# The first half of the output projection between two pairs of score products, with the masks, the C product and the softmax inverses of VectorE reordered to follow

### What is the reference?

```python
q = jnp.einsum('bsd,hed->bhse', x, W_Q)
k = jnp.einsum('bsd,hed->bhse', x, W_K)
v = jnp.einsum('bsd,hed->bhse', x, W_V)
scores = jnp.einsum('bhse,bhme->bhsm', q, k) * scale
scores = jnp.where(causal, jnp.float32(-1000000000.0), scores)
pattern = jax.nn.softmax(scores, axis=-1)
z = jnp.einsum('bhsm,bhme->bhse', pattern, v)
out = jnp.einsum('bhse,hde->bsd', z, W_O)
...
def step(state, inp):              # selective scan, independent of the attention until the gating
    d, b, c, u = inp
    dA = jnp.exp(d[..., None] * A)
    state = state * dA + (d * u)[..., None] * b[:, None, :]
    y = jnp.einsum('bdn,bn->bd', state, c)
    return (state, y)
...
x = _layernorm(x + _L0_attn_ref(x, ...), axis=-1)
x = _layernorm(x + _L0_xattn_ref(ctx_1024, x, ...), axis=-1)
x = _layernorm(x + _L0_ffn_ref(x, ...), axis=-1)
```

### Which lines change?

In TensorE's program the first half of a head's output projection (4 token tiles, 12 matmuls) moves from behind all four score products to between those of batches 0 and 1 and those of batches 2 and 3. In VectorE's program the C product moves from behind the four masks to between the first two and the last two; the inverses of batches 0 and 1 stay ahead of the scan step, and those of batches 2 and 3 move behind it. The first pair keeps its order on VectorE, and so does the last head. ScalarE's and GpSimd's programs are the same as before. No work is added or left out.

```diff
--- before.py
+++ after.py
@@ -1154,9 +1154,9 @@
                 dve.tensor_tensor_reduce(prob[:, b, P:], bank(g)[:, P:3 * P], mask[:, :], 1.0, 3.0e38, ALU.add, ALU.min,
                                          smin[:, b, 1:2]).then_inc(bank_read, 1)
 
-            def row_inverses(n):
-
-                for b in range(BATCH):
+            def row_inverses(n, b0=0, b1=BATCH):
+
+                for b in range(b0, b1):
                     dve.wait_ge(exp_done, 8 * n + 2 * b + 2)
                     dve.reciprocal(sinv[:, b, :], ssum[:, b, :]).then_inc(inv_done, 1)
 
@@ -1247,6 +1247,8 @@
                             lo_qk(z_lo, z_hi, gb + z + c, hbase + hz + c, c)
                     if nxt:
                         for b in range(BATCH):
+                            if b == BATCH // 2 and not first:
+                                times_c(s + 1, j + 1, loads)
                             mask_scores(b, gb + S_U + b, base + S_U + b + 1)
                     if a == 15:
                         route_top(0)
@@ -1254,18 +1256,18 @@
                         scan(1, j + 1)
                         times_c(s + 1, j + 1, loads)
                     elif not first:
-                        times_c(s + 1, j + 1, loads)
+                        row_inverses(2 * p + i + 1, 0, 2)
                         if i == 1:
-                            row_inverses(2 * p + i + 1)
                             scan(0, j + 2)
+                            row_inverses(2 * p + i + 1, 2, BATCH)
                             for t in range(2):
                                 lo_v(t, PRE_UNITS + V_U + t, PRE_HI + PAIR_HI * p + 20 + t)
                             times_c(2, j + 2, 32 * (p + 1))
                         else:
-                            row_inverses(2 * p + i + 1)
                             if a == 14:
                                 lo_x2(0)
                             scan(0, j + 2)
+                            row_inverses(2 * p + i + 1, 2, BATCH)
                     if a == 0:
                         softplus_quad(0, 2)
                         softplus_quad(0, 3)
@@ -1653,9 +1655,10 @@
                         pe.wait_ge(bank_read, before + z + c if nxt else before + pt + 2 * c + 5)
                         context(gb + z + c, i, c, half is not None)
                     if nxt:
-                        for b in range(BATCH):
+                        for b in range(BATCH // 2):
                             pe.wait_ge(bank_read, before + S_U + b)
                             scores(gb + S_U + b, b)
+                        pe.wait_ge(bank_read, before + S_U + 2)
                     else:
                         gate_up(0, 0)
                         pe.wait_ge(bank_read, before + z + 5)
@@ -1664,6 +1667,10 @@
                     pe.wait_ge(wo_s, WO_NEED[a] if tail else a + 1)
 
                     out_projection(here, 0 if half is None else half, 0, False)
+                    if nxt:
+                        for b in range(BATCH // 2, BATCH):
+                            pe.wait_ge(bank_read, before + S_U + b)
+                            scores(gb + S_U + b, b)
                     if tail and a == 14:
                         turn_x2(0)
                 if not last:
```

### What did one profiled run look like?

One profiled execution on the slowest core, in us unless ns is written; L12 is line 12 of the kernel. 1 busy time (PEld: TensorE's weight loads), 2 busy tenths in 40 slices (PEclk: granted clock), 3 DMA queues, 4 the chain that ended last, 5 costly groups with the idle time before them and its releaser, 6 DMA issues.

```text
span 615.4 us, 10501 instructions
## 1 busy us (share of the span) xinstructions
PE 569.5 (93%) x3592; PEld 498.9 (81%) x3592; DVE 441.7 (72%) x830; ACT 378.3 (61%) x882; POOL 426.2 (69%) x364
## 2 busy tenths in 40 slices
PE   6898899999999999999989896799999999999995
PEld 4657887988989889888878774678888888888884
DVE  2858989999899798998999888754444444444545
ACT  4799689868888678776997935275443232323223
POOL 3916866786788859974464897667996766676763
PEclk9999899999999999999999999989999999999998
DMA  6052355645766675665474564256443434333421
GB/s 245 1 153 63 86 154 104 170 96 145 166 136 149 144 162 138 158 143 129 99 208 88 147 157 128 87 154 183 154 149 86 120 112 115 109 108 95 118 68 68
DMA packets 40265, 78.40 MB, mean 127 GB/s; under 512 B 4532, under 2 KB 13116, under 8 KB 40092
## 3 DMA queue, kind: packets, MB, share of 16 engines
q1 hardware_dynamic: 34864, 60.11, 34.2%
q0 software_dynamic: 4736, 16.78, 14.1%
q10 hardware_dynamic: 620, 0.94, 0.7%
HBM read 58.94 MB, written 2.10 MB: 99 GB/s over the span
## 4 chain that ended last, share of the span: by engine, by line
PE 52%; DVE 20%; ACT 15%; issue 5%; POOL 4%; DMA 2%; SPq 0%; ACTq 0%; DVEq 0%; POOLq 0%
PE ring L1498 12%; PE ring L1500 12%; PE ring L1499 12%; DVE state L1166 6%; PE acc L1498 5%; PE acc L1499 5%; PE acc L1500 5%; DVE stage L1174 3%; ACT prob L799 2%; DVE pT_lo L1110 2%; ACT prob L808 2%; ACT prob L797 2%; DVE z_lo L1110 2%; ACT prob L806 1%; POOL dbu L481 1%
## 5 line engine op out<-in xcount | busy, mean ns | idle before, releaser
L1392 DVE TENSOR_TENSOR over_v_hi<-over_pT_hi,ring 128x512 f32<-128x512 f32 x56 | 38.4, 685 | 101.8 <-PE ring L1500 93.8
L514 POOL TENSOR_TENSOR dbu<-dtu,bc 128x1024 f32<-128x1024 f32 x32 | 82.5, 2579 | 22.9 <-DVE state L1166 19.3
L1498 PE MATMUL ring<-xT_hi,wqk_hi 128*128 128x512 f32 x208 | 84.1, 404 | 8.2 <-DVE over_v_hi L1392 3.9
L1002 ACT ACTIVATE over_pT_hi<-ring 128x512 f32<-128x512 f32 x56 | 33.4, 598 | 85.4 <-PE ring L1500 83.6
L1499 PE MATMUL ring<-xT_lo,wqk_hi 128*128 128x512 f32 x208 | 81.9, 394 | 0.0
L1500 PE MATMUL ring<-xT_hi,wqk_lo 128*128 128x512 f32 x208 | 81.8, 393 | 0.0
L1166 DVE TENSOR_TENSOR_SCAN state<-da,dbu 128x1024 f32<-128x1024 f32 x31 | 77.6, 2504 | 0.9 <-ACT da L814 0.9
L1405 DVE TENSOR_TENSOR over_v_hi<-over_v_hi,over_v_lo 128x512 f32<-128x512 f32 x54 | 60.0, 1114 | 12.9 <-DMA over_v_lo<-w_blocks 7.4
L1498 PE MATMUL ring<-xT_hi,over_u 128*128 128x512 f32 x144 | 57.3, 398 | 4.3 <-DVE v_lo L1110 1.7
L674 POOL TENSOR_TENSOR q_lo<-over_v_hi,q_hi 128x512 fp32r<-128x512 f32 x28 | 36.7, 1316 | 32.7 <-ACT q_hi L1009 32.7
L1174 DVE TENSOR_TENSOR stage<-state,bc 128x1024 f32<-128x1024 f32 x32 | 57.2, 1787 | 0.1
(11 more groups left out here) (229 smaller groups left out, 1984.1 us busy)
## 6 DMA issues: line engine op xcount, KB each, us to landing
bc<-bc_dram SPq DMA_DIRECT2D x64, 256.0 KB, 4.5
y<-stage POOLq DMA_DIRECT2D x31, 512.0 KB, 6.9
over_v_lo<-w_blocks SPq DMA_DIRECT2D x16, 512.0 KB
over_v_lo<-w_blocks SPq DMA_DIRECT2D x22, 256.0 KB
wqk_raw<-in_wqk SPq DMA_DIRECT2D x18, 256.0 KB, 4.0
wv_raw<-in_wf SPq DMA_DIRECT2D x14, 256.0 KB, 2.8
wqk_raw<-in_wf SPq DMA_DIRECT2D x14, 256.0 KB, 2.7
dt<-in_wf SPq DMA_DIRECT2D x12, 256.0 KB, 2.8
```

Of the source, the lines that this page charges most:

```text
L514: pool.tensor_tensor(dbu[:, s % 2, :].rearrange("p (m t) -> p m t", t=CH), dtu[:, :, half * CH:(half + 1) * CH], b_all[:, s, :].unsqueeze( ...
L1392: dve.tensor_tensor(hid[:, s], silu_g[:, s], bank(3 + 2 * c), ALU.mult).then_inc(hid_d, 1)
L1498: pe.matmul(dst, lhs[0], rhs[0], start=start and n == 0, stop=False, skip_group_check=True)
```

### How long did it take before?

| what | value |
|---|---|
| time, median of 3 runs | 622.42 us (619.44 to 623.82) |
| profiled execution, its own time | 617.5 us |
| its span | 615.4 us |
| TensorE matmul busy | 569.5 us (93%) |
| VectorE busy | 441.7 us (72%) |
| ScalarE busy | 378.3 us (61%) |
| GpSimd busy | 426.2 us (69%) |
| chain that ended last, by engine | PE 52%, DVE 20%, ACT 15%, issue 5%, POOL 4%, DMA 2% |

### What did the forecast say?

It took the path through VectorE and ScalarE to bound first heads of pairs, TensorE mostly second heads. From 622.4 us it added 6.3 for later scaling, took back 1 for VectorE's vanished waits: 627.7, predicted as 627.5 us, range 620 to 632.

### Did it help?

The edit cost 3.5% of the run time.

| | before | after |
|---|---|---|
| time, median | 619.44 us (617.3 to 623.82, 5 runs) | 641.19 us (639.18 to 643.25, 5 runs) |
| ratio after / before | | 1.0346, 95% interval 1.0309 to 1.0383 |
| profiled execution: time, span | 617.5 us, 615.4 us | 641.19 us, 639.2 us |
| mean granted clock of TensorE, profiled execution | 0.992 | 0.970 |
| scan L1166, mean of one | 2504 ns | 2752 ns |

The account below looks back on a forecast made before the run.

Parts of the forecast that it names:

- Step 1: First heads of a pair: C product ahead of the masks of batches 2 and 3 starts scaling 0.7 to 1.1 us later.
- Step 2: On VectorE, inverses of batches 2 and 3 behind the scan end before ScalarE wants them; no delay counted.
- Step 3: Seven first heads of pairs, each delayed 0.7 to 1.1 us, make 5 to 8 us in all.
- Step 4: TensorE's output projection move alone should buy little: the projection awaits the same low part, the last score product ends as before.

### Why was the prediction wrong?

The prediction was 627.5 us, range 620 to 632, with "within 1%" as the likeliest outcome; that is 5.1 us above the 622.4 us from which it started. The time is 641.19 us, 3.5% above before. The direction of the delay was right, its sum was too small by a factor of about four.

**The main cause.** The C product stands in front of the masks of batches 2 and 3. Done alone in the old kernel, this one move gave 637.08 us against 617.91 us, a ratio of 1.0306, where the whole change gives 1.0346. Behind it ScalarE starts the last two batches' exponentials later and scales the probabilities later, VectorE makes the low parts of the queries later, and TensorE waits at the transposes, which need both. With the C product moved alone its idle time there went from 4.5 to 12.8 us, with the whole change to 15.6 us; of these, 1.8, 5.0 and 7.6 us are put down to the scaled probabilities and 2.4, 7.5 and 7.6 us to the low parts of the queries. About half of the loss in time comes through the granted clock, as told below.

**Step 1, the path through masks, exponentials, inverses and scaling: the right path, mis-sized.** In a first head of a pair the prediction had scaling start 1.1 us later with a C product of 2.38 us, 0.7 us with one of 1.53 us. In the head from which it was read the product then took 1.92 us, and scaling started 0.68 us later, 5.39 us instead of 4.71 us behind the first mask. ScalarE stood idle for 1.08 us between batch 1 and batch 2. But the prediction took the lengths of the C product over from before. Moved ahead by two masks, the product overlaps more of GpSimd's B product: in one head it began 1.22 us instead of 0.12 us ahead of the B product's end and took 2.30 us instead of 1.21 us. Over the 13 heads its mean rose from 1.46 to 2.03 us. So the seven first heads were delayed by 0.68 to 2.24 us, together 8.5 us where the sum had 6.3 us, and the six second heads, for which it had nothing, by 0.7 to 1.6 us each.

**Step 2, that the inverses behind the scan end before ScalarE wants them: wrong in the changed kernel.** The prediction gave no length for the scan; with one of 2.3 us, as most are, it would have held in the same head by our estimate (inverses done at about 229.0 us, ScalarE free for them at 230.2 us). There the scan took 4.43 us and the second pair of scalings waited 0.88 us for its inverses. The transposes waited 2.12 us: the 0.56 us of before, 0.68 us of later exponentials and these 0.88 us. The scans' mean rose from 2504 to 2752 ns, 7.7 us over all 31. So what VectorE no longer waited for the last exponentials (6.6 us between 60 and 370 us) is about what its scans got longer by; the prediction had counted 1 us of it as a gain. Alone in the old kernel, though, the split of the inverses cost only 0.9%, and with all inverses put back ahead of the scan the changed kernel still took 637.19 us: a side cause. The low parts of the queries stand behind the scan in either order.

**Step 3, the sum of 5 to 8 us over seven heads: mis-sized.** TensorE's idle time, from 13 us on, rose by 9.7 us, from 33.5 to 43.2 us. The seven waits for scaled probabilities that the prediction read as seven first heads lie in six heads, and six of them are under 0.2 us. Second heads of pairs lose as well: in the one behind the head above, the queries waited 1.14 us for a low part of the values, which stood behind another scan of 4.44 us.

**Step 4, that TensorE's move alone should buy little: only half of it.** It bought nothing, but it also costs: alone it gave 629.2 us, a ratio of 1.0187. The sum had no term for it. On top of the C product's move it added nothing that can be seen: the two together, with the inverses as before, gave 1.0311, the C product alone 1.0306. The last scores now come behind 12 matmuls of the output projection, and the last masks and exponentials behind them; TensorE's waits for scaled probabilities went from 1.8 us in 8 to 4.9 us in 14 waits.

**The step that was missing: the clock.** The sum counted each wait once. Yet behind some waits the granted clock stood at half for a stretch of 3.4 us or more, with 512-column matmuls 0.43 us apart instead of 0.23 us. The profiled execution spent 34.1 us in nine such stretches ahead of its end, against 6.8 us in two before. Four of the nine followed waits of 1.1 to 2.6 us at the transposes. Three more stood at other waits of 0.9 to 2.4 us for low parts, one at a wait of 2.5 us that before has too, and one (near 37 us) behind nothing that changed. Not every wait brought one: behind waits of 2.12 us (at 232 us) and 1.13 us (at 147 us) the clock stayed at full. Over all executions the clock's part, taken as span x (1 - granted clock), is 18.3 - 7.0 = 11.3 us, as much as all other losses together. The test: with 4 matmuls of zeros put ahead of the transposes where the waits were, and 4 ahead of the router's product, the half-clock stretches between 60 and 380 us went from seven to none, and the kernel ran in 635.44 us instead of 641.19 us, though it did more work. Its clock part is 10.3 us instead of 18.3 us, in executions that do not overlap. On the cost of such a stretch, the Trainium skill, page "TensorE: Matmul & The Clock Gate", section "HAM oscillation — how this bites in real kernels", takes half of the time at half clock as the penalty. By that rule 27.3 us more give an estimate of 13.7 us, and with 9.7 us of idle time the trace agrees, 23.4 of 23.8 us.

**What stays open.** The clock's part scatters: executions of one kernel differ in it by up to 9 us (the C product alone: 9.5 to 18.5 us), and one of the stretches at half (near 37 us in the trace after) stands ahead of the first instruction that the change moved. So single differences of 3 us or less between these kernels are not read as effects. That the longer scans and C products come from GpSimd is read from the overlap in the traces; no run took GpSimd's products away. No run had the two other moves together without the C product's, so the C product is shown to be enough for most of the loss, not to be needed for it. Why one wait is followed by half clock and another of the same length is not is open too.

### What carries over to other kernels?

An operation that another engine needs next must not stand behind a long one that nobody waits for: ask of every reordering which engine is fed first, and by how much its last input moves. Ask also what the moved operation will now overlap with on the neighbouring engine: here 1.1 us earlier meant 1.1 us longer. On a TensorE as busy as this one (91 to 93%), price a new wait of 1 to 3 us at more than its length, since the matmuls behind it may run at half clock, and read the granted clock of the traces before and after next to the idle time. When a wait disappears from one engine, look at the mean length of its other operations before it is called a gain.

### What did the runs show of the hardware?

A scan on VectorE and a product on GpSimd that begin nearly together did not run together here. After the change, a product and a scan began 0.12 us apart; then, before the change, a pair that began 0.38 us apart in the other order (timelines of VectorE and GpSimd):

```profile
226.56 4.43 DVE L1166 TENSOR_TENSOR_SCAN state<-da,dbu 128x1024 f32<-128x1024 f32 x1
...
226.44 2.41 POOL L514 TENSOR_TENSOR dbu<-dtu,bc 128x1024 f32<-128x1024 f32 x1
```

```profile
234.22 2.57 DVE L1166 TENSOR_TENSOR_SCAN state<-da,dbu 128x1024 f32<-128x1024 f32 x1
...
234.60 4.40 POOL L514 TENSOR_TENSOR dbu<-dtu,bc 128x1024 f32<-128x1024 f32 x1
```

The one that began first took 2.41 and 2.57 us (most B products in these traces take 2.4 us, most scans 2.3 us), the other 4.4 us, nearly the sum of both. A small shift in VectorE's order thus decides which engine loses 2 us. The Trainium skill, page "SBUF — State Buffer", section "SBUF: two separate sides", calls the port pair that VectorE and GpSimd share "an exclusive lock, not a bandwidth split", which goes to whichever starts first; the two pairs of rows agree with it. Other pairs do not, by their recorded starts. After the change a scan began 0.05 us ahead of another of GpSimd's products (184.15 and 184.20 us), and yet it was the scan that took 4.86 us. In the kernel with the C product alone the scan began 0.29 us ahead of that product (183.58 and 183.87 us) and took 5.09 us, the product 2.64 us. So the recorded start alone does not tell which of the two will be the long one.
